# Expert rows weighted on leaving PSUM and scattered with addition into three DRAM sums

## The edit

The weights of a token's four experts travel with its row into the slot table (a 258th word), and the 257th word is the token's row and not the pair's number. So the weights of the first group of eight tiles are worked out before the first rows are moved, those of the other groups two parts per step. ScalarE's copy out of PSUM multiplies by the weight. The scatter adds in the DMA to one of three DRAM tables of 4224 rows, tile u to table u mod 3, and waits until scatter u-3 has landed. Blanks go with weight 0 to 128 spare rows. The three tables are filled with zeros ahead, by three DMAs of 4.3 MB each behind the weight loads. The end loads the three tables into the space of the expert weights and adds them to the rows, four tiles an instruction.

```diff
+SUMS = 3
+SUM_ROWS = TOKENS + P
+SUM_GROUPS = [(a, min(a + 4, TT)) for a in range(1, TT - 4, 4)] + [(29, 31), (31, 32)]
+PARTS_PER_STEP = 2
...
+            for m in sums_dram:
+                sp.dma_start(m.rearrange("(p t) d -> p t d", p=P),
+                             blank[:, 0:D].unsqueeze(1).to_broadcast([P, SUM_ROWS // P, D])).then_inc(zeroed, 16)
...
+            for g, (a, b) in enumerate(SUM_GROUPS):
+                for m in range(SUMS):
+                    sp.dma_start(sums[m][:, a:b, :], sum_tiles[m][:, a:b, :]).then_inc(sums_in[g], 16)
+            for g, (a, b) in enumerate(SUM_GROUPS):
+                sp.wait_ge(tile_summed, g + 1)
                 sp.dma_start(out_rest[:, :, (a - 1) * D:(b - 1) * D],
                              x_sb[:, a:b, :].rearrange("p j d -> p (j d)")).then_inc(stored, 16)
-            for n in range(TT - 1):
-                if n >= LOADS:
-                    sp.wait_ge(tile_summed, n - LOADS + 1)
-                sp.dma_start(load4[:, n % LOADS].rearrange("p k d -> p (k d)"), pair_tiles[:, n + 1, :]
-                             ).then_inc(pairs_in[n % LOADS], 16)
...
+            pool.wait_ge(zeroed, 16 * SUMS)
             def scatter(u):
                 pool.wait_ge(y_ready, u + 1)
-                pool.indirect_dma_start(out=pairs_dram,
+                if u >= SUMS:
+                    pool.wait_ge(scattered[(u - SUMS) % OUTS], 16 * ((u - SUMS) // OUTS + 1))
+                pool.indirect_dma_start(out=sums_dram[u % SUMS],
                                         out_offset=bass.IndirectOffsetOnAxis(
-                                            ap=xg[:, u % RING, D:ROW].bitcast(I32), axis=0),
-                                        in_=yb[u % OUTS], in_offset=None, bounds_check=PAIRS - 1,
-                                        oob_is_err=False).then_inc(scattered[u % OUTS], 16)
+                                            ap=xg[:, u % RING, D:D + 1].bitcast(I32), axis=0),
+                                        in_=yb[u % OUTS], in_offset=None,
+                                        compute_op=ALU.add).then_inc(scattered[u % OUTS], 16)
...
-                    act.activation(yb[u % OUTS], y_ps(s), ACT.Copy).then_inc(y_ready, 1)
+                    act.activation(yb[u % OUTS], y_ps(s), ACT.Copy, scale=xg[:, u % RING, D + 1:ROW]
+                                   ).then_inc(y_ready, 1)
...
+            for part in range(WEIGHT_PARTS):
+                weights(part)
+
             def set_ids(n):
...
+                dve.tensor_scalar(ids, row_0[:, :], float(n + 1), None, ALU.add).then_inc(ids_set, 1)
+                dve.tensor_copy(xg[:, r:r + TOPK, D + 1:ROW].rearrange("p r a -> p (r a)"), wts[:, n + 1, :]
+                                ).then_inc(ids_set, 1)
...
-                        ins = dve.scalar_tensor_tensor(x_sb[:, m + 1, :], load4[:, m % LOADS, k, :],
-                                                       wts[:, m + 1, k:k + 1], x_sb[:, m + 1, :], ALU.mult, ALU.add)
...
+            for g, (a, b) in enumerate(SUM_GROUPS):
+                dve.wait_ge(sums_in[g], 16 * SUMS)
+                for m in range(SUMS):
+                    ins = dve.tensor_tensor(x_sb[:, a:b, :], x_sb[:, a:b, :], sums[m][:, a:b, :], ALU.add)
```

More of the change, by code:

```diff
@@ L48 @@
 POOL_GROUPS = [2, 3]
-OUT_GROUPS = [(1, 9), (9, 17), (17, 25), (25, 28), (28, 30), (30, 32)]
-LOADS = 8
 N_MASKS = 20
@@ L104 @@
 RING = MOVES * TOPK
-ROW = D + 1
+ROW = D + 2
+SUMS = 3
+SUM_ROWS = TOKENS + P
+SUM_GROUPS = [(a, min(a + 4, TT)) for a in range(1, TT - 4, 4)] + [(29, 31), (31, 32)]
 BLANKS = 26
@@ L162, in build_program @@
         slots_dram = nc.dram_tensor("slots_dram", (SLOT_TILES * P, ROW), F32).ap()
+        sums_dram = [nc.dram_tensor(f"sums_dram{i}", (SUM_ROWS, D), F32).ap() for i in range(SUMS)]
         xn = sb("xn", [P, 4, D])
@@ L177, in build_program @@
         blank = sb("blank", [P, ROW])
-        pair_0 = sb("pair_0", [P, TOPK], I32)
+        row_0 = sb("row_0", [P, TOPK], I32)
         w0 = sb("w0", [P, E])
@@ L196, in build_program @@
         hot_b = piece(2, 2).bitcast(BF16).rearrange("p (k t e) -> p k t e", k=TOPK, e=E)
-        load4 = gu_w[:, 0:2 * LOADS].rearrange("p (s e) c i -> p s (e c i)", s=LOADS
-                                               ).rearrange("p s (k d) -> p s k d", k=TOPK)
+        sums_in_gu = gu_w[:, :].rearrange("p e c i -> p (e c i)").rearrange("p (m t d) -> p m t d", m=SUMS - 1, d=D)
+        sums = [sums_in_gu[:, 0], sums_in_gu[:, 1], dn_w]
         small = sb("small", [P, 7, TT * GROUPS])
@@ L310, in build_program @@
         parts_scattered = sem("parts_scattered")
-        pairs_in = [sem(f"pairs_in{s}") for s in range(LOADS)]
+        zeroed = sem("zeroed")
+        sums_in = [sem(f"sums_in{g}") for g in range(len(SUM_GROUPS))]
         added = sem("added")
@@ L333, in build_program @@
         slot_tiles = slots_dram.rearrange("(u p) d -> p u d", p=P)
-        pair_tiles = pairs_dram.rearrange("(p t k) d -> p t (k d)", t=TT, k=TOPK)
+        sum_tiles = [m[0:TOKENS, :].rearrange("(p t) d -> p t d", t=TT) for m in sums_dram]
         tile_order = list(range(1, TT)) + [0]
@@ L352, in _ @@
             sp.dma_start(sdn_w[:, :, :], sh_down).then_inc(shared_w_in, 16)
-            sp.wait_ge(blank_made, 2)
+            sp.wait_ge(blank_made, 3)
             for u in range(0, SLOT_TILES, BLANKS):
@@ L392, in _ @@
             sp.wait_ge(parts_scattered, 1)
-            def store(a, b):
+            for g, (a, b) in enumerate(SUM_GROUPS):
[3 more added lines that the diff above has]
+                sp.wait_ge(tile_summed, g + 1)
                 sp.dma_start(out_rest[:, :, (a - 1) * D:(b - 1) * D],
                              x_sb[:, a:b, :].rearrange("p j d -> p (j d)")).then_inc(stored, 16)
-            for n in range(TT - 1):
-                if n >= LOADS:
-                    sp.wait_ge(tile_summed, n - LOADS + 1)
-                sp.dma_start(load4[:, n % LOADS].rearrange("p k d -> p (k d)"), pair_tiles[:, n + 1, :]
-                             ).then_inc(pairs_in[n % LOADS], 16)
[L404 to L411, removed]
+            sp.wait_ge(stored, 16 * (1 + len(SUM_GROUPS)))
         @block.gpsimd
@@ L448, in _ @@
             pool.memset(blank[:, 0:D], 0.0).then_inc(blank_made, 1)
-            pool.iota(blank[:, D:ROW].bitcast(I32), [[0, 1]], base=PAIRS, channel_multiplier=0).then_inc(blank_made, 1)
+            pool.iota(blank[:, D:D + 1].bitcast(I32), [[0, 1]], base=TOKENS, channel_multiplier=1).then_inc(blank_made, 1)
+            pool.memset(blank[:, D + 1:ROW], 0.0).then_inc(blank_made, 1)
             inverse_root(ROOTS[0])
@@ L465, in _ @@
                             allow_small_or_imprecise_dtypes=True))
-            const(pool.iota(pair_0[:, :], [[1, TOPK]], base=0, channel_multiplier=TT * TOPK))
+            const(pool.iota(row_0[:, :], [[0, TOPK]], base=0, channel_multiplier=TT))
             const(pool.affine_select(lower[:, :], ones_b[:, :], [[1, P]], ALU.is_gt, 0.0, base=0,
@@ L491, in _ @@
             for n in range(TT - 1):
-                pool.wait_ge(ids_set, n + 1)
+                pool.wait_ge(ids_set, 2 * n + 2)
                 for k in range(TOPK):
@@ L1265, in _, with weights @@
             dve.sem_inc(slots_ready, 1)
+            sum4 = small[:, 6, 0:TT]
+            hot_score = cnt.rearrange("p (t e) -> p t e", e=E)
+            def weights(part):
+                g, part = divmod(part, WEIGHT_PARTS)
+                a, b = GROUPS_OF_TILES[g]
+                k, reduce = divmod(part, 2)
+                if k < TOPK and not reduce:
+                    seq(dve.tensor_tensor(hot_score[:, a:b], hot_b[:, k, a:b], sc3[:, a:b], ALU.mult))
+                elif k < TOPK:
+                    seq(dve.tensor_reduce(wts[:, a:b, k:k + 1], hot_score[:, a:b], AX.X, ALU.add))
+                elif not reduce:
+                    seq(dve.tensor_reduce(sum4[:, a:b], wts[:, a:b, :], AX.X, ALU.add))
+                    seq(dve.tensor_scalar(sum4[:, a:b], sum4[:, a:b], 1e-20, None, ALU.add))
+                else:
+                    seq(dve.reciprocal(sum4[:, a:b], sum4[:, a:b]))
+                    seq(dve.tensor_scalar(sum4[:, a:b], sum4[:, a:b], ROUTE_SCALE, None, ALU.mult))
+                    seq(dve.tensor_tensor(wts[:, a:b, :], wts[:, a:b, :],
+                                          sum4[:, a:b].unsqueeze(2).to_broadcast([P, b - a, TOPK]), ALU.mult))
+            for part in range(WEIGHT_PARTS):
+                weights(part)
             def set_ids(n):
@@ L1272, in set_ids @@
                         dve.wait_ge(moved[r + k], 16 * (n // MOVES))
-                ids = xg[:, r:r + TOPK, D:ROW].rearrange("p r a -> p (r a)").bitcast(I32)
-                dve.tensor_scalar(ids, pair_0[:, :], float((n + 1) * TOPK), None, ALU.add).then_inc(ids_set, 1)
+                ids = xg[:, r:r + TOPK, D:D + 1].rearrange("p r a -> p (r a)").bitcast(I32)
```

(19 more changed lines are left out.)

## What the kernel has to compute

```python
topk_w = jnp.take_along_axis(scores, topk_idx, axis=1)
topk_w = topk_w / (topk_w.sum(-1, keepdims=True) + 1e-20)
topk_w = topk_w * SCALE                       # 2.5
...
hidden_vals = gate_vals * up_vals
expert_out = jnp.einsum('tei,ehi->teh', hidden_vals, down_w)
sel = jnp.take_along_axis(expert_out, topk_idx[:, :, None], axis=1)
mixed = (sel * topk_w[:, :, None].astype(sel.dtype)).sum(1)
...
return mixed + shared
```

## The kernel as it stood

| | us |
|---|---|
| median of 3 runs (lowest to highest) | 639.48 (638.36 to 641.98) |
| the profiled execution's own time | 642.92 |
| its span in the profile | 641.1 |
| PE busy | 469.6 |
| DVE busy | 291.9 |
| POOL busy | 291.1 |
| ACT busy | 254.0 |

### One profiled run, no edit

How to read it: one execution, slowest core, us unless ns; L and a number is a source line. 1 busy time by engine, 2 the same in 40 slices (tenths; PEclk the granted TensorE clock), 3 DMA queues, 4 the chain that set the end, 5 groups by cost and what they waited for, 6 DMA issues and landing times.

```text
span 641.1 us, 9220 instructions
## 1 busy us (share of the span) xinstructions
PE 469.6 (73%) x2264; PEld 346.6 (54%) x2264; DVE 291.9 (46%) x948; ACT 254.0 (40%) x705; POOL 291.1 (45%) x304
## 2 busy tenths in 40 slices
PE   0599444817779786979779999999999999990000
PEld 0498322303346454545446888888888888770000
DVE  3985678595355232323223333322233332232997
ACT  0267311116434453545331555555555555450000
POOL 4362011037576565656560365556666556551000
PEclk9978555565798897989898999999999999996555
DMA  8999999822222222222223155555455555426996
GB/s 233 267 287 272 290 289 349 365 126 91 75 99 83 78 95 75 83 83 91 83 91 99 60 166 155 161 153 153 152 156 153 163 160 160 135 98 223 409 410 250
DMA packets 60135, 110.97 MB, mean 173 GB/s; under 512 B 7978, under 2 KB 45357, under 8 KB 58161
## 3 DMA queue, kind: packets, MB, share of 16 engines
q1 hardware_dynamic: 47264, 76.67, 38.9%
q0 software_dynamic: 12384, 32.59, 14.7%
q10 hardware_dynamic: 432, 1.08, 0.5%
HBM read 53.01 MB, written 58.60 MB: 174 GB/s over the span
## 4 chain that ended last, share of the span: by engine, by line
PE 58%; DVE 20%; ACT 6%; another core or an unknown queue 5%; issue 5%; POOL 2%; DMA 2%; SPq 0%; POOLq 0%; ACTq 0%; DVEq 0%
PE two_banks L847 29%; PE two_banks L884 9%; DVE x_sb L1384 8%; PE two_banks L825 6%; ACT loopb L603 4%; PE two_banks L854 3%; PE two_banks L879 3%; PE two_banks L679 1%; PE two_banks L874 1%; DVE stats L966 1%; PE two_banks L758 1%; PE two_banks L794 1%; DMA x_sb<-in_x 1%; PE two_banks L672 1%
## 5 line engine op out<-in xcount | busy, mean ns | idle before, releaser
L503 POOL DMA_INDIRECT pairs_dram<-routing,loopb x134 | 131.8, 984 | 114.1 <-issue 79.1
L497 POOL DMA_INDIRECT slots_dram<-loopb,slot_i x124 | 120.7, 974 | 76.5 <-issue 33.7
L847 PE MATMUL two_banks<-gu_w,loopb 128*128 x536 | 138.4, 381 | 1.7 <-ACT loopb L617 1.7
L1332 DVE TENSOR_TENSOR loopb<-loopb,two_banks 128x128 f32<-128x128 f32 x134 | 38.5, 287 | 155.7 <-ACT loopb L626 137.7
L847 PEld LDWEIGHTS two_banks<-gu_w,loopb 128*128 128x128 f32 x536 | 91.4, 190 | 9.3 <-issue 2.2
L617 ACT ACTIVATE loopb<-two_banks 128x256 f32<-128x256 f32 x165 | 62.8, 381 | 85.0 <-PE two_banks L825 62.2
L847 PE MATMUL two_banks<-sgu_w,loopb 128*128 128x512 f32 x124 | 73.8, 726 | 21.5 <-issue 14.4
L884 PE MATMUL two_banks<-dn_w,loopb 128*128 x268 | 80.4, 383 | 0.0
L603 ACT ACTIVATE loopb<-x_sb,shift,rstd 128x256 f32<-128x256 f32 x124 | 63.9, 588 | 12.2 <-DVEq L1265 12.2
L1339 DVE COPY loopb<-two_banks 128x128 f32<-128x128 f32 (+1 forms) x198 | 60.4, 305 | 13.3 <-PE two_banks L854 12.6
L825 PE MATMUL two_banks<-ident,loopb 128*128 128x128 f32 x330 | 64.3, 278 | 2.2 <-ACT loopb L603 1.0
(11 more groups left out here) (193 smaller groups left out, 504.2 us busy)
## 6 DMA issues: line engine op xcount, KB each, us to landing
slots_dram<-blank SPq DMA_DIRECT2D x6, 3341.0 KB, 34.2
loopb<-slots_dram SPq DMA_DIRECT2D x134, 128.5 KB
gu_w<-pairs_dram SPq DMA_DIRECT2D x31, 512.0 KB, 6.2
gu_w<-in_gate_up SPq DMA_DIRECT2D x4, 2048.0 KB, 25.0
dn_w<-in_down SPq DMA_DIRECT2D x4, 1024.0 KB, 8.2
x_sb<-in_x SPq DMA_DIRECT2D x3, 1024.0 KB, 14.7
out<-x_sb SPq DMA_DIRECT2D x3, 1024.0 KB
pairs_dram<-routing,loopb POOLq DMA_INDIRECT x134
```

What stands on the lines that cost most here:

```text
L497: pool.indirect_dma_start(out=slots_dram, out_offset=bass.IndirectOffsetOnAxis(ap=slot_i[:, at:at + 1], axis=0), in_=xg[:, r, 0:ROW], in_o ...
L503: pool.indirect_dma_start(out=pairs_dram, out_offset=bass.IndirectOffsetOnAxis(ap=xg[:, u % RING, D:ROW].bitcast(I32), axis=0), in_=yb[u % ...
L847: ins = pe.matmul(o, rows[:, c, :], w, start=(c == 0), stop=(c == KC - 1))
```

## On the chip

The kernel now needs 3.8% more time.

The changed kernel takes 664.26 us (median of 10 runs, 659.88 to 666.55) beside 639.42 us for the kernel before (10 runs). The ratio is 1.0385, with a 95% interval of 1.0348 to 1.0423: slower by 3.9%. An execution now and then falls into a slower state, and ratios are taken from fast runs alone, so that one can differ from the quotient of the two medians. The profiled span grew from 641.1 to 664.3 us.

A forecast was written before the change was run, and what follows sets the result against it. The prediction took TensorE to bound the expert steps and the DMA engines, in place of VectorE, the end. Its terms summed as 639.5 - 13 + 4.5 + 2 + 1 = 634 us, range 625 to 664.

The forecast's parts named there:

- The end: Final stretch: DMA engines replace VectorE as pace, 16.3 MB in 40 to 46 us instead of 57, about 13 us back.
- The weights ahead of the moves: Before the first shared step: about 13 short VectorE operations for the first group's weights, costing 4 to 5 us.
- the zeros: Filling tables with 13 MB where the DMA engines are a quarter busy: 2 us on slower moves.
- The expert steps: 31 steps in 50 us, TensorE busy without a gap at 1.61 us each, GpSimd needing 0.98 us of that.
- +1 us for these steps and the landing: After the expert steps: 1 us added for the later landing of the last scatter.
- The landing: Expert steps: waiting for the scatter three before leaves 4.2 us; an adding scatter should fit, a plain one lands after 2.2.
- the rival that I had named: Expert steps: adding scatter lands after 5.5 us, step 2.0 us, 134 steps grow 55 us, near 690; slower overall 0.35.
- Room for the additions on the DMA engines: Expert steps: the DMA engines, half busy, have room for an addition that also reads its target.
- The sum: Whole kernel: 639.5 - 13 + 4.5 + 2 + 1 = 634 us, range 625 to 664.

## Afterwards

### Why the prediction was wrong

The main cause of the slower kernel is GpSimd's own time for an adding scatter. A plain indirect scatter of 128 rows holds GpSimd for 0.98 us, an adding one for 1.56 us, and 0.30 us pass before the next can start. So a scatter needs 1.86 us where TensorE's expert step needs 1.63 us, and GpSimd, which had 0.34 us to spare in each step, sets the pace of the 134 steps. The number that shows it: with the addition alone put into the kernel before, the step grew from 1.646 to 1.864 us and the kernel from 639.87 to 670.66 us, a ratio of 1.0488. With plain writes put back in the changed kernel, the ratio to the kernel before fell from 1.0385 to 0.9897 (interval 0.9782 to 1.0013); with every other scatter adding, it was 0.9944 (0.9909 to 0.9979).

Point by point:

- **The end, forecast 13 us shorter: right in mechanism and nearly in size.** From the last landing to the end the kernel took 59.1 us before and 44.2 after, 14.9 us less. VectorE's 124 weighted additions became 27 long plain ones, and the end is now set by the DMA engines, which ran at about 410 GB/s, the upper edge of the 350 to 410 that I had assumed. The Trainium skill, in "DMA: Bandwidth & Descriptors", section "Anatomy of one DMA", puts the data movement of a DMA issued from GpSimd at its bytes divided by 436e9 a second. The loads and stores here were issued by SyncE; their rate comes near that figure and stays under it, 425 GB/s in the fullest slice.
- **The weights ahead of the moves, 4.5 us, and the zeros, 2 us: the first was there, the second not shown.** VectorE's chain holds 4.7 us for the first group's weights (142.2 to 146.9 us), and the first row is moved at 148.6 us, 4.0 us later than before (144.6). In five more kernels with the weights ahead it was moved at 149.2 to 150.5 us, and with the old order and 17 MB of zeros at 144.2. Yet in the profiled pair the first scatter started only 2.0 us later (362.9 against 360.9). The start of that stage differs by several us between profiles: the other five with the weights ahead began it at 366 to 372 us. The kernel before with 17 MB of zeros began it at 355.5 us, so no delay by zeros is seen. Against 360.9 us, weights and zeros together cost 2 to 11 us in these profiles (11 with the double amount of zeros); their net cost was not measured more closely.
- **The expert steps, "GpSimd needs 0.98 us" of TensorE's 1.61: this is the step that failed.** I took the plain scatter's price for the adding one and asked only whether the DMA would land in time and find room. It was the price of issuing that rose, by 0.58 us, and GpSimd had but 0.34 us of slack. In the kernel before, GpSimd stands idle 0.64 us between two scatters; that was a wait for the next tile plus a bare 0.30 us, as its last scatters, 1.29 us apart, had shown. The forecast had +1 us for these steps and the landing; they took 34.8 + 1.4 us.
- **The landing, forecast to come under 4.2 us after a scatter's start, so that no wait for the scatter three before is felt: mostly right.** The last adding scatter landed 3.6 us after its start, a plain one 2.2 us. Under load some land later: the scatter three after the one of 572.22 us had to wait for it until 578.78, some 6.5 us. Such waits, 10 in all, cost 5.8 us: with six tables in turn in place of three the 133 steps took 247.8 us instead of 253.6. So the rival that I had named (landing after 5.5 us, 690 us) named the right stage and the wrong step: GpSimd's own time, not the landing.
- **Room for the additions on the DMA engines, then half busy: right.** They rose from 0.52 to 0.86 busy in the steps, but with each row cut to a quarter they were 0.59 busy and the pace stayed at 1.87 us.
- **The sum.** 2.0 + 34.8 + 1.4 - 14.9 = 23.2 us (rounded), from 641.1 to 664.3 us of span. The forecast was 634 us with a range up to 664; the median of 664.26 us lies just above it, and on the other side of no change. That the range's upper end came so near is luck: no term of the sum, and none of the rivals, stood for GpSimd's own time.

The Trainium skill, in "DMA: Bandwidth & Descriptors", section "SWDGE vs HWDGE vs iDMA", says that an accumulating DMA can be issued only from GpSimd, whose cores build the descriptors in software. The trace agrees so far as it shows: the scatters run on the queue that it calls software_dynamic, and it's GpSimd that is held. The same page's section "Anatomy of one DMA" calls descriptor generation a small and variable part of a DMA's fixed time. No run shows how much of GpSimd's 1.56 us is descriptor generation. But its whole time on a scatter is not small beside the 3.6 us to the landing, and with one scatter right behind the other it was the pace of a stage: the measurement decides.

What stays open: with plain writes in the changed kernel the steps took 1.714 us and not 1.646, some 9 us in all, though GpSimd needed but 1.26 us. GpSimd's waits that end with a landing hold 5 us there beyond the bare gap, and no wait of TensorE between 380 and 590 us ends with the load of a slot tile, so a late landing is not shown to have reached TensorE. No run with plain writes and a longer distance was made. Nor is it shown why GpSimd is held longer by an adding scatter.

### What to carry to other kernels

Price an instruction that gets a new option anew on the engine that issues it, not only on the path of its data: an indirect scatter that adds held GpSimd for 1.56 us instead of 0.98, with rows of 1 KB as with rows of 256 bytes. Read the slack of an engine that is off the critical path from places where it runs without waiting (here the last scatters, 1.29 us apart in steps of 1.63); a change that costs more than this slack is paid in every step. As long as GpSimd's mean time for a scatter, with the gap, stays under the step, additions cost little: with every other scatter adding, the steps took 1.68 us, beside 1.65 without any and 1.91 with all.

### What the runs showed of the hardware

- GpSimd's time for an indirect scatter of 128 rows: 0.96 to 0.98 us plain (128 rows of 1 KB), 1.56 us adding, with the check of bounds or without it. Adding with rows of 256 bytes: 1.56 us. Adding with 64 rows of 1 KB: 1.40 us; from the two counts, an estimate of 1.25 us fixed and 2.4 ns a row.
- The DMA engines work far more for an adding scatter. The queue tables from 400 to 500 us, before and after:

```profile
q0 software_dynamic: 2975, 7.39, 21.9%
...
pairs_dram<-routing,loopb POOLq DMA_INDIRECT x62
```

```profile
q0 software_dynamic: 7633, 6.95, 58.5%
...
sums_dram<-routing,loopb POOLq DMA_INDIRECT x54
```

That is 0.35% of the 16 engines' time for one plain scatter and 1.08% for one adding one, three times as much for the same rows (the columns are packets, MB and share of 16 engines in 100 us, and the counts of scatters). The packets rise as much, from 48 a scatter to 141. Had GpSimd been fast enough, this would have been the next thing to watch: at a step of 1.63 us, 61 scatters in 100 us, an estimate of 66% for them and about 29% for the loads.
- In the one profile with 17 MB of zeros ahead, which filled the DMA engines to 1.00 from 150 to 200 us while the rows were moved, the first scatter did not start later (355.5 us, against 360.9 without them).
